# Two-layer transformer with a state-space mixer on one core: head of the mixer in its own program, loops written out, one tile of squares

## Chip, core, metric

One core of a Trainium2 chip. The metric is the device time of one execution in microseconds (us); the time before is a median of three runs. Engines: PE is TensorE (PEld its weight loads), DVE VectorE, ACT ScalarE, POOL GpSimd, SP SyncE, which issues the DMAs.

## What is computed

512 tokens (2 sequences of 256) of width 512, all in float32, pass two layers; the norm has no weights.

```python
x = L0_attn_x
x = x + _L0_attn_ref(_layernorm(x, axis=-1), L0_attn_wq, L0_attn_wk, L0_attn_wv, L0_attn_wo)
x = x + _L0_ffn_ref(_layernorm(x, axis=-1), L0_ffn_W_gate, L0_ffn_W_up, L0_ffn_W_down)
x = x + _L1_attn_ref(_layernorm(x, axis=-1), L1_attn_in_proj_w, L1_attn_conv_w, L1_attn_conv_b, L1_attn_dt_bias, L1_attn_A_log, L1_attn_D, L1_attn_norm_w, L1_attn_out_w)
x = x + _L1_ffn_ref(_layernorm(x, axis=-1), L1_ffn_W_gate, L1_ffn_W_up, L1_ffn_W_down)
```

The first layer's attention has 32 heads of 128 on 8 key-value heads, with rotary tables. The second layer's "attention" is a state-space mixer with 128 heads in 8 groups: gate, x, B, C and a time step dt are projected from the normed tokens; x, B and C pass a convolution of four taps and a silu; `dt = softplus(dt + dt_bias)`, its product with `-exp(A_log)` is summed along the tokens (`cum`), exponentials of differences of `cum` weigh the tokens among each other and a state that is carried on; the result is gated, divided by the root of its mean square in each group, and projected back. Both feed-forwards are `(silu(x Wg) * (x Wu)) Wd` with 1376 inner columns.

## The kernel before

Every product of float32 matrices is three matmuls (helper `product`, L91 to L93): each operand is split in a high part, rounded by ACT, and a low part, the difference, by POOL or DVE. The program is a row of blocks, each with an instruction stream per engine; the engines meet between blocks. Before a step of another engine is used, a stream waits on its semaphore.

In order: inputs; first norm; attention, a loop over key-value heads (seven turns of a `Fori`, an eighth written behind it), whose steps follow a hand-written order; feed-forward f0; norm n2, a block of its own (DVE normalises tile t at L167, PE transposes it at L176, ACT rounds at L182, DVE takes the low part at L186); `mixer_tables`, a block; `mixer`; feed-forward f1.

`mixer_tables` projects dt (24 matmuls into two banks z), softplus on ACT and DVE (L733 to L778), and turns it to tokens (PE L757), multiplies by the rate (DVE L787), sums it along the tokens with a triangle of ones (L762), spreads the last row of each chunk (L766). POOL builds the triangle and masks.

`mixer` first zeroes u, o_hi, o_lo and a part of the exponents in a small block. Then come 16 steps, 8 groups times 2 sequences: a `Fori` of four turns with four steps written out in each. A step has 18 projections `project(n)`, of 12 matmuls each, from weights that SP loads, ACT rounds (L1149) and POOL subtracts (L1061) in a ring of three, and the scan over two chunks of tokens with its output product (`out(w, j)`), which belongs to the step before. PE takes them in a written order:

```python
for n in range(NPROJ - 1):
    project(n)
    if n == 1:
        w.need("tab", 2)
```

Behind project(1) PE transposes the step's cum table (L1496). In each step DVE sums the squares of the gated output in two halves of four tiles (L1557, into square_sum[:, 0] and [:, 1]), four times in a step; PE adds the two halves over the partitions with two matmuls against ones (L1354, L1355) into one column, and POOL takes the root. The counts that streams wait for depend on the loop's variable; the first stage of the mixer loads the first three weights and gives each engine its starting counts (L940, one semaphore increment for each counted name).

`feed_forward` ends with the down projection: seven inner tiles k pass through all four token tiles, then the last four (DR of them) are taken token tile by token tile, behind one wait for the low parts of all eleven tiles (`d_lo_done`, POOL L1840).

## Time and profile before

| | us |
|---|---|
| median of three runs | 3092.75 (3091.22 to 3095.5) |
| the profiled execution | 3087.03 |
| its span | 3085.3 |
| PE busy | 2937.7 |
| DVE, ACT, POOL busy | 1966.3, 1592.0, 1258.5 |
| end of f0 to first projection of the mixer | 58.52 |

The span is the time from the first to the last recorded instruction. A PE matmul that is recorded with 0.39 us starts 0.23 us after the one ahead of it when PE is full, since matmuls overlap; so PE's pace is read from starts, not from lengths. "Idle" in brackets is what the engine waited before an instruction, with the instruction that ended the wait; "issue" is a wait that the profile does not name.

### The profile page before, as it was taken

How to read it: one execution, taken by the hardware profiler on the slowest of the kernel's cores; microseconds unless marked ns; L12 is line 12 of the kernel's file. 1: busy time of each engine (PE TensorE's matmuls, PEld its weight loads, DVE VectorE, ACT ScalarE, POOL GpSimd, SP SyncE). 2: the span in 40 equal slices, each digit the busy share in tenths (PEclk: the TensorE clock that was granted, in tenths of full speed). 3: DMA queues.
4: the chain of work that ended last, by engine and by line, in shares of the span. 5: the costliest groups of instructions: out<-in, count | busy, mean ns of one | idle time of the engine just before them, and what ended most of it. 6: DMA issues, size and time to landing. Idle time of an engine off the chain costs nothing. (4 is left out here: it accounts for less than half of the span.)

```text
span 3085.3 us, 51455 instructions
## 1 busy us (share of the span) xinstructions
PE 2937.7 (95%) x16052; PEld 2358.6 (76%) x16052; DVE 1966.3 (64%) x3120; ACT 1592.0 (52%) x3095; POOL 1258.5 (41%) x973
## 2 busy tenths in 40 slices
PE   5999999999989869999999999999999999999899
PEld 4888888888878747777777777777777777777687
DVE  4666566656754237777668677666776776776651
ACT  3565566556622055655555565565566556555310
POOL 3343333333211134455445445545544544554321
PEclk9999999999989979999999999999999999999999
DMA  1100000000011012211121121121122122211111
GB/s 69 35 34 20 14 34 34 20 14 34 1 48 40 23 46 63 63 54 51 50 71 42 43 83 46 30 87 53 28 73 63 32 61 63 57 48 49 42 47 51
DMA packets 75089, 139.99 MB, mean 45 GB/s; under 512 B 13472, under 2 KB 16800, under 8 KB 73824
## 3 DMA queue, kind: packets, MB, share of 16 engines
q1 hardware_dynamic: 74848, 137.08, 14.8%
q8 instruction: 114, 1.87, 0.2%
q14 instruction: 127, 1.04, 0.1%
HBM read 134.16 MB, written 2.10 MB: 44 GB/s over the span
## 5 line engine op out<-in xcount | busy, mean ns | idle before, releaser
L1061 POOL TENSOR_TENSOR mx_w_lo<-mx_raw,mx_w_hi 128x512 fp32r<-128x512 f32 x291 | 378.6, 1304 | 467.3 <-ACT mx_w_hi L1149 467.3
L381 POOL TENSOR_TENSOR at_by_cos<-at_by_cos,at_by_sin 128x512 f32<-128x512 f32 x80 | 103.5, 1294 | 352.3 <-DVE at_by_sin L524 352.3
L91 PE MATMUL mx_O<-mx_o_hi,mx_u_lo 128*128 128x512 f32 x520 | 218.5, 420 | 11.5 <-POOL mx_u_lo L1051 11.5
L1051 POOL TENSOR_TENSOR mx_u_lo<-mx_u,mx_u_hi 128x512 fp32r<-128x512 f32 x130 | 170.7, 1320 | 97.3 <-ACT mx_u_hi L1141 97.2
L617 ACT ACTIVATE at_prob<-at_score,rope_rows 128x512 f32<-128x512 f32 (+3 forms) x256 | 131.4, 526 | 150.2 <-DVE rope_rows L543 150.2
L93 PE MATMUL mx_O<-mx_o_hi,mx_u_hi 128*128 128x512 f32 x520 | 204.1, 393 | 0.0
L92 PE MATMUL mx_O<-mx_o_lo,mx_u_hi 128*128 128x512 f32 x520 | 204.1, 392 | 0.0
L1616 DVE TENSOR_TENSOR mx_pairs<-mx_A,mx_cb 128x512 f32<-128x512 f32 x256 | 164.4, 684 | 59.3 <-ACT mx_A L1226 39.7
L1149 ACT ACTIVATE mx_w_hi<-mx_raw 128x512 fp32r<-128x512 f32 x291 | 178.1, 624 | 40.7 <-PE mx_A L93 20.6
L1581 DVE SCALAR_TENSOR_TENSOR mx_acc<-mx_A,mx_conv_s,mx_acc 128x511 f32<-128x511 f32 (+2 forms) x192 | 143.4, 747 | 84.7 <-ACT mx_acc L1180 80.1
L1088 POOL TENSOR_TENSOR mx_grown<-mx_grown,mx_skipT 128x512 f32<-128x512 f32 x96 | 120.4, 1276 | 156.2 <-DVE mx_grown L1624 156.2
L91 PE MATMUL mx_A<-keep_xT_hi,mx_w_lo 128*128 128x512 f32 x384 | 158.5, 413 | 25.0 <-POOL mx_w_lo L1061 17.8
L1141 ACT ACTIVATE mx_u_hi<-mx_u 128x512 fp32r<-128x512 f32 x130 | 82.0, 630 | 184.4 <-DVE mx_u L1649 184.4
L1581 DVE SCALAR_TENSOR_TENSOR mx_acc<-mx_Y,mx_conv_s,mx_acc 128x511 f32<-128x511 f32 (+2 forms) x192 | 143.1, 747 | 47.8 <-ACT mx_acc L1180 43.3
L91 PE MATMUL at_proj<-keep_xT_hi,at_wq_lo 128*128 128x512 f32 x384 | 156.2, 407 | 18.2 <-DVE at_by_sin L524 13.6
L1226 ACT ACTIVATE mx_A<-mx_A 128x512 f32<-128x512 f32 x256 | 137.1, 577 | 54.0 <-PE mx_A L1440 53.0
L1557 DVE TENSOR_REDUCE mx_square_sum<-mx_square 128x128 f32<-128x512 f32 x130 | 139.4, 1072 | 39.1 <-ACT mx_square L1146 39.1
L1081 POOL TENSOR_TENSOR mx_x_late<-mx_x_dt,mx_rest_s 128x1024 f32<-128x1024 f32 x48 | 91.4, 1904 | 166.7 <-PE mx_S L1486 87.0
L91 PE MATMUL mx_Y<-keep_xT_hi,mx_w_lo 128*128 128x512 f32 x384 | 154.1, 401 | 0.0
L93 PE MATMUL mx_A<-keep_xT_hi,mx_w_hi 128*128 128x512 f32 x384 | 152.7, 398 | 0.0
L92 PE MATMUL mx_A<-keep_xT_lo,mx_w_hi 128*128 128x512 f32 x384 | 152.4, 397 | 0.0
L93 PE MATMUL at_proj<-keep_xT_hi,at_wq_hi 128*128 128x512 f32 x384 | 151.4, 394 | 0.0
(252 smaller groups left out, 8771.4 us busy)
## 6 DMA issues: line engine op xcount, KB each, us to landing
mx_raw<-in_w_mix SPq DMA_DIRECT2D x355, 256.0 KB, 2.6
rope_stage<-in_w_qkv SPq DMA_DIRECT2D x8, 1536.0 KB, 6.6
f_raw<-in_L_gu SPq DMA_DIRECT2D x18, 512.0 KB, 3.4
rope_stage<-in_w_o SPq DMA_DIRECT2D x8, 1024.0 KB, 5.3
f_d_raw<-in_L_d SPq DMA_DIRECT2D x20, 256.0 KB, 2.9
tables_signs<-mx_parts SPq DMA_DIRECT2D x192, 4.0 KB, 1.8
keep_resid<-in_x SPq DMA_DIRECT2D x1, 2048.0 KB, 8.2
out<-keep_resid SPq DMA_DIRECT2D x8, 256.0 KB, 2.0
```

Of the source, the lines that this page charges most:

```text
L91: pe.matmul(out, w_lo, x_hi, start=first, stop=False, **kw)
L92: pe.matmul(out, w_hi, x_lo, start=False, stop=False, **kw)
L93: return pe.matmul(out, w_hi, x_hi, start=False, stop=last, **kw)
L617: act.activation(prob[:, n % 2, P_AT[t]:P_AT[t] + w], score[bk][:, at:at + w], ACT.Exp, bias=negmax[:, n % 2, t:t + 1], scale=SCALE, accum ...
L1051: pool.tensor_tensor(u_lo[:, m], u[:, m], u_hi[:, m].bitcast(F32), ALU.subtract)\
L1061: pool.tensor_tensor(w_lo[:, n % WS], raw[:, at], w_hi[:, n % WS].bitcast(F32), ALU.subtract)\
L1088: pool.tensor_tensor(grown[:, m], grown[:, m], skipT[:, m, toks(c)], ALU.add).then_inc(q["z_done"], 1)
L1149: act.activation(w_hi[:, n % WS], raw[:, at], ACT.Copy).then_inc(q["w_hi"], 1)
L1226: act.activation(A[n % 2][:], A[n % 2][:], ACT.Exp).then_inc(q["e_done"], 1)
L1557: dve.tensor_reduce(square_sum[:, h], square[:].rearrange("p m t -> p t m"), AX_X, ALU.add)\
L1581: dve.scalar_tensor_tensor(acc[:, ci % 2, t:], bank_of(n)[:, 0:SEQ - t], conv_s[:, ci, 3 - t:4 - t], acc[:, ci % 2, t:], ALU.mult, ALU.add)\
L1616: dve.tensor_tensor(pairs[:, n % PS], A[n % 2][:].rearrange("p (h t) -> p h t", h=4), cb[:, (n // QUADS) % 2].unsqueeze(1).to_broadcast([P ...
```

## The change

(1) The loops over key-value heads (attention) and over groups (mixer) become Python loops: the same steps, written out for every turn; the waits' counts become constants. (2) Norm n2, `mixer_tables` and the zeroing block become the first stage of the mixer's own streams, in its own buffers and banks. On PE the first step's projections 0, 1 and 2 stand behind the dt projection, its turn to tokens and its sums; the transposes of the cum table come after project(2) in the first step. (3) DVE's second reduction takes the first one's result as a fifth tile, so square_sum is one tile and PE has one matmul for it. (4) The last part of the down projection waits for the low parts one by one.

```diff
         def steps(eng, step):
-            with eng.Fori(0, KV - 1) as kv:
+            for kv in range(KV - 1):
                 step(kv, turns(kv, body), False)
             step(KV - 1, turns(KV - 1, final), True)
...
-def mixer(nc, keep, w_mix):
+def mixer(nc, keep, w_mix, w_dt, dt_bias, a_log, conv, norm_w, d_skip):
...
-        square, square_sum = s.sb("square", [P, MT // 2, P]), s.sb("square_sum", [P, 2, P])
+        square, square_sum = s.sb("square", [P, MT // 2 + 1, P]), s.sb("square_sum", [P, P])
...
             if first_stage:
                 first_stage()
-            with eng.Fori(0, GROUPS // 2) as i:
-                for g in (2 * i, 2 * i + 1):
-                    for b in range(BATCH):
-                        body(Step(eng, g, b))
+            for g in range(GROUPS):
+                for b in range(BATCH):
+                    body(Step(eng, g, b))
             if last_stage:
...
+        norm = Norm(s, keep, lambda t: gateT[:, t, :], A + Y)
+        z, soft = (x_dt[:, n].rearrange("p (b t) -> p b t", b=BATCH) for n in range(2))
+        step_a = x_dt[:, 2].rearrange("p (c h) -> p c h", c=CHUNKS)
+        dt_raw = x_dt[:, 3, 0:KT * MH].rearrange("p (k h) -> p k h", k=KT)
+        dt_hi, dt_lo = u_hi[:, 0:KT], u_lo[:, 0:KT]
+        full, upto, last_row, zeros = (skipT[:, 0, n * P:(n + 1) * P] for n in range(4))
+        future, alog, rate = (skipT[:, 1, n * P:(n + 1) * P] for n in range(3))
+        one_hot = skipT[0:96, 4:8].rearrange("p m t -> p (m t)").rearrange("p (h t) -> p h t", h=GH)
+        bias = mean_square
...
+        z_bank, dt_bank, sum_bank, total_bank = S, (T, O), S, (T, O)
...
+            sp.dma_start(dt_raw, w_dt).then_inc(w_loaded, 16)
             for n in range(WS):
                 at = raw_of(1, "next", n)
                 sp.dma_start(raw[:, at], w_mix[n * P:(n + 1) * P, :, :]).then_inc(raw_in[at], 16)
+            sp.dma_start(bias[:], dt_bias).then_inc(rows_loaded, 16)
+            sp.dma_start(alog, a_log.to_broadcast([P, MH])).then_inc(rows_loaded, 16)
+            sp.dma_start(keep["conv"][:], conv).then_inc(tables_loaded, 16)
+            sp.dma_start(keep["norm"][:], norm_w).then_inc(tables_loaded, 16)
+            sp.dma_start(keep["skip"][:], d_skip).then_inc(tables_loaded, 16)
...
+                pool.memset(u[:], 0.0).then_inc(zeroed, 1)
+                norm.root(pool)
+                pool.wait_ge(dt_hi_done, 1)
+                pool.tensor_tensor(dt_lo, dt_raw, dt_hi.bitcast(F32), ALU.subtract).then_inc(dt_lo_done, 1)
                 for n in range(WS):
                     pool.wait_ge(q["w_hi"], NPROJ + n + 1)
                     low_weights(n, raw_of(1, "next", n))
+                pool.memset(full, 1.0).then_inc(blank, 1)
+                pool.memset(zeros, 0.0).then_inc(blank, 1)
+                pool.memset(one_hot, 0.0).then_inc(blank, 1)
...
+                pool.memset(parts[96:99], 1.0).then_inc(row_ones, 1)
...
+            def zero_out(buf, h):
+                act.activation(buf[:, tiles_of(h)].rearrange("p m c -> p (m c)"),
+                               u[:, 0, 0:1].to_broadcast([P, MT // 2 * HID]), ACT.Copy).then_inc(o_zeroed, 1)
+
             def first_stage():
+                act.wait_ge(w_loaded, 16)
+                act.activation(dt_hi, dt_raw, ACT.Copy).then_inc(dt_hi_done, 1)
+                for t in range(ST):
+                    norm.high(act, t)
                 for n in range(WS):
                     at = raw_of(1, "next", n)
                     act.wait_ge(raw_in[at], 16)
                     high_weights(n, at)
+                for t in range(ST, TT):
+                    norm.high(act, t)
+                act.wait_ge(zeroed, 1)
+                zero_out(o_hi, 0)
+                zero_out(o_lo, 0)
+                act.wait_ge(rows_loaded, 32)
+                act.activation(rate, alog, ACT.Exp).then_inc(rate_done, 1)
+                act.wait_ge(z_done, 2)
+                act.activation(soft, z, ACT.Abs).then_inc(soft_done, 1)
+                act.wait_ge(soft_done, 1)
+                act.activation(soft, soft, ACT.Exp, scale=-1.0).then_inc(soft_done, 1)
+                act.wait_ge(soft_done, 2)
+                act.activation(soft, soft, ACT.Ln, bias=1.0).then_inc(soft_done, 1)
+                zero_out(o_hi, 1)
+                zero_out(o_lo, 1)
+                for h in range(2):
+                    act.wait_ge(sum_full, h + 1)
+                    act.activation(chunks(keep["cum"], h), banked(sum_bank[h]), ACT.Copy).then_inc(sum_done, 1)
+                for h in range(2):
+                    act.wait_ge(total_full, h + 1)
+                    act.activation(chunks(keep["total"], h), banked(total_bank[h]), ACT.Copy).then_inc(total_done, 1)
+                act.wait_ge(cast, 3)
...
-                pe.matmul(T[:, 2 * P:2 * P + 1], square_sum[:, 0], ones[:, 0:1], start=True, stop=False)
-                pe.matmul(T[:, 2 * P:2 * P + 1], square_sum[:, 1], ones[:, 0:1], start=False, stop=True)\
+                pe.matmul(T[:, 2 * P:2 * P + 1], square_sum[:], ones[:, 0:1], start=True, stop=True)\
                   .then_inc(q["ss"], 1)
...
+                def dt_tokens():
+                    pe.wait_ge(dt_by_head, 1)
+                    for h in range(2):
+                        for c in range(CH):
+                            mm = pe.transpose(dt_bank[h][:, toks(c)], z[:, h, toks(c)], ident[:])
+                        mm.then_inc(dt_full, 1)
+
+                def sums():
+                    pe.wait_ge(built, 4)
+                    for h in range(2):
+                        pe.wait_ge(a_done, h + 1)
+                        pe.matmul(banked(sum_bank[h]), upto, chunks(step_a, h), start=True, stop=True)\
+                          .then_inc(sum_full, 1)
+
+                def totals():
+                    for h in range(2):
+                        pe.wait_ge(sum_done, h + 1)
+                        pe.matmul(banked(total_bank[h]), last_row, chunks(keep["cum"], h), start=True, stop=True)\
+                          .then_inc(total_full, 1)
+                    pe.wait_ge(total_done, 2)
+                    pe.wait_ge(row_ones, 1)
+                    pe.wait_ge(cast, 3)
+                    pe.wait_ge(o_zeroed, 4)
+
+                first = w.it == 0
                 for n in range(NPROJ - 1):
                     project(n)
-                    if n == 1:
+                    if first and n < 3:
+                        (dt_tokens, sums, totals)[n]()
+                    if n == (2 if first else 1):
                         w.need("tab", 2)
...
+            def first_stage():
+                for t in range(TT):
+                    norm.turn(pe, t)
+                pe.wait_ge(dt_lo_done, 1)
+                for b in range(BATCH):
+                    pe.wait_ge(norm.lo_done, ST * (b + 1))
+                    span = slice(b * SEQ, (b + 1) * SEQ)
+                    for k in range(KT):
+                        mm = product(pe, z_bank[b][:], dt_hi[:, k], dt_lo[:, k], xT_hi[:, k, span], xT_lo[:, k, span],
+                                     k == 0, k == KT - 1)
...
                 w.need("sq", 2 * j + h + 1)
-                w.after("ss", j)
-                dve.tensor_reduce(square_sum[:, h], square[:].rearrange("p m t -> p t m"), AX_X, ALU.add)\
+                if h == 0:
+                    dst, terms = square[:, MT // 2], MT // 2
+                else:
+
+                    w.need("sq_sum", 2 * j + 1)
+                    w.after("ss", j)
+                    dst, terms = square_sum[:], MT // 2 + 1
+                dve.tensor_reduce(dst, square[:, 0:terms].rearrange("p m t -> p t m"), AX_X, ALU.add)\
                    .then_inc(q["sq_sum"], 1)
 
             def mean(w, j):
...
+            def first_stage():
+                norm.add_eps(dve)
+                for b in range(BATCH):
+                    for t in range(ST * b, ST * b + ST):
+                        norm.normalise(dve, t)
+                    for t in range(ST * b, ST * b + ST):
+                        norm.low(dve, t)
+                dve.wait_ge(rows_loaded, 32)
+                for b in range(BATCH):
+                    dve.wait_ge(z_full, b + 1)
+                    dve.tensor_scalar(z[:, b], z_bank[b][:], bias[:], None, ALU.add).then_inc(z_done, 1)
+                dve.wait_ge(soft_done, 3)
+                dve.wait_ge(z_done, 2)
...
+                dve.scalar_tensor_tensor(z, z, 0.0, soft, ALU.max, ALU.add).then_inc(dt_by_head, 1)
...
+                dve.wait_ge(tables_loaded, 48)
+                dve.wait_ge(sum_done, 2)
+                dve.wait_ge(total_done, 2)
...
-            pe.wait_ge(d_lo_done, FT)
             pe.wait_ge(h_lo_done, BATCH * FT)
             for t in range(TT):
                 for k in range(FT - DR, FT):
+                    if t == 0:
+                        pe.wait_ge(d_lo_done, k + 1)
                     mm = down(k, t)
...
-        layernorm(nc, keep, "n2", False)
...
-            mixer_tables(nc, keep, *(a[n] for n in ("w_dt", "dt_bias", "a_log", "conv", "norm", "d_skip")))
-            mixer(nc, keep, a["w_mix"])
+            mixer(nc, keep, *(a[n] for n in ("w_mix", "w_dt", "dt_bias", "a_log", "conv", "norm", "d_skip")))
```

PE at the head of the mixer, before: dt's last product, the turn to tokens (L757), the sums (L762), the totals (L766), then the block's end and project(0).

```order
L93 MATMUL dt_z<-keep_xT_hi,dt_w_hi 128x512
L757 MATMUL dt_dt<-keep_ident,dt_z 128x128 x8
L762 MATMUL dt_sum<-dt_step_a,dt_upto 128x512 x2
L766 MATMUL dt_total<-tables_cum,dt_last_row 128x512 x2
L67 UNCONDITIONAL_BRANCH
L1342 UNCONDITIONAL_BRANCH
L943 UNCONDITIONAL_BRANCH
L91 MATMUL mx_A<-keep_xT_hi,mx_w_lo 128x512
L92 MATMUL mx_A<-keep_xT_lo,mx_w_hi 128x512
```

And in the change, where z lies in bank S and dt in T and O (the last dt product, then project(0), the turn to tokens L1424, project(1), the sums L1431, project(2), the totals L1437, the cum table's transposes L1454):

```order
L93 MATMUL mx_S<-keep_xT_hi,mx_u_hi 128x512
L91 MATMUL mx_A<-keep_xT_hi,mx_w_lo 128x512
L92 MATMUL mx_A<-keep_xT_lo,mx_w_hi 128x512
...
L1424 MATMUL mx_T<-keep_ident,mx_x_dt 128x128 x4
L1424 MATMUL mx_O<-keep_ident,mx_x_dt 128x128 x4
L91 MATMUL mx_A<-keep_xT_hi,mx_w_lo 128x512
...
L1431 MATMUL mx_S<-mx_x_dt,mx_skipT 128x512 x2
L91 MATMUL mx_Y<-keep_xT_hi,mx_w_lo 128x512
...
L1437 MATMUL mx_T<-tables_cum,mx_skipT 128x512
L1437 MATMUL mx_O<-tables_cum,mx_skipT 128x512
L1454 MATMUL mx_T<-keep_ident,mx_cum_s 96x128 x4
```

Three projections have moved up among the tables' products, and no branch lies between them.

ACT at the same place, before: the softplus' last function, the copies of cum and total (L740, L743), the zeroing (L989), the first weights (L1149).

```order
L737 ACTIVATE dt_soft<-dt_soft 128x1024
L740 ACTIVATE tables_cum<-dt_sum 128x512 x2
L743 ACTIVATE tables_total<-dt_total 128x512 x2
L989 ACTIVATE mx_o_hi<-mx_u 128x2048
L989 ACTIVATE mx_o_lo<-mx_u 128x2048
...
L1149 ACTIVATE mx_w_hi<-mx_raw 128x512 x3
L1141 ACT_TABLE_LOAD
L1141 ACTIVATE mx_u_hi<-mx_u 128x512
```

And in the change, from the start of its first stage: dt's weights, four token tiles of the norm, the first three mixer weights, four tiles, half of the zeroing (L1236), exp(A_log), then the softplus:

```order
L1241 ACTIVATE mx_u_hi<-mx_x_dt 128x512
L182 ACTIVATE keep_xT_hi<-mx_A 128x4x128 x2
L182 ACTIVATE keep_xT_hi<-mx_Y 128x4x128 x2
L1051 ACTIVATE mx_w_hi<-mx_raw 128x512 x3
L182 ACTIVATE keep_xT_hi<-mx_A 128x4x128 x2
...
L1236 ACTIVATE mx_o_hi<-mx_u 128x2048
L1236 ACTIVATE mx_o_lo<-mx_u 128x2048
L1254 ACTIVATE mx_skipT<-mx_skipT 128x128
L1256 ACTIVATE mx_x_dt<-mx_x_dt 128x1024
```

The rounding of the first three weights now stands ahead of the softplus instead of behind the zeroing.

## Rows read from the trace of the kernel before

**Rows 1.** The page, busy times of PE, PEld, DVE, ACT, POOL, with shares and counts.
```profile
PE 2937.7 (95%) x16052; PEld 2358.6 (76%) x16052; DVE 1966.3 (64%) x3120; ACT 1592.0 (52%) x3095; POOL 1258.5 (41%) x973
```

**Rows 2.** Windows: start:end length, busy (count) of PE, PEld, DVE, ACT, POOL; PEclk, DMA share, GB/s.
```profile
200.00:300.00 100.00, 95.98 (x535) 83.05 (x534) 62.24 (x118) 58.41 (x149) 36.94 (x29) 1.00 0.07 26
1250.00:1350.00 100.00, 99.78 (x586) 76.91 (x585) 68.58 (x103) 55.39 (x98) 49.58 (x39) 1.00 0.15 41
...
1069.83:1128.35 58.52, 23.04 (x73) 16.30 (x73) 19.45 (x37) 22.48 (x26) 14.60 (x16) 0.68 0.09 24
1046.90:1050.30 3.40, 3.40 (x10) 2.64 (x9) 0.27 (x1) 0.00 (x0) 0.00 (x0) 0.50 0.00 0
1566.38:1572.50 6.12, 6.12 (x14) 4.77 (x15) 3.34 (x8) 0.61 (x2) 2.46 (x2) 0.50 0.30 91
```

**Rows 3.** Timeline of PE between the feed-forward and the mixer: start, length.
```profile
1074.91 3.68 PE L176 MATMUL n_turned<-keep_ident,n_normed 128*128 128x128 f32 x16 [5.09 <-DVE n_normed L167]
...
1088.71 0.79 PE L91 MATMUL dt_z<-keep_xT_hi,dt_w_lo 128*128 128x512 f32 x1 [6.90 <-POOL dt_w_lo L706]
...
1096.84 0.39 PE L93 MATMUL dt_z<-keep_xT_hi,dt_w_hi 128*128 128x512 f32 x1
1103.88 1.97 PE L757 MATMUL dt_dt<-keep_ident,dt_z 128*128 128x128 f32 x8 [6.65 <-DVE dt_z L778]
1107.32 3.75 PE L762 MATMUL dt_sum<-dt_step_a,dt_upto 128*128 128x512 f32 x4 [1.47 <-DVE dt_step_a L787]
1110.86 2.32 PE L766 MATMUL dt_total<-tables_cum,dt_last_row 128*128 128x512 f32 x4
1128.35 0.79 PE L91 MATMUL mx_A<-keep_xT_hi,mx_w_lo 128*128 128x512 f32 x1 [15.16 <-POOL mx_w_lo L1061]
```

**Rows 4.** Timeline of DVE there, and DVE's semaphore increments (line L940): count, ns, first and last.
```profile
1074.31 3.74 DVE L167 TENSOR_SCALAR n_normed<-keep_resid,keep_meanvar,keep_rstd 128x512 f32<-128x512 f32 x8 [1.75 <-POOL keep_rstd L161]
...
L940 DVEq EVENT_SEMAPHORE  x17: 21/21/21, 1123.2 to 1124.7; - x17
```

**Rows 5.** PE's transposes of the decay table, once in each step: group, timeline.
```profile
L1496 PE MATMUL mx_T<-keep_ident,mx_cum_s x64: 270/273/273, 1135.7 to 2770.2; 128*96 128x128 f32 x64
...
1243.99 0.60 PE L1496 MATMUL mx_T<-keep_ident,mx_cum_s 128*96 128x128 f32 x4
...
1351.72 0.60 PE L1496 MATMUL mx_T<-keep_ident,mx_cum_s 128*96 128x128 f32 x4
```

**Rows 6.** PE at the mixer loop's three returns.
```profile
1566.38 0.79 PE L91 MATMUL mx_A<-keep_xT_hi,mx_w_lo 128*128 128x512 f32 x1 [4.22 <-issue]
...
2003.87 0.49 PE L91 MATMUL mx_A<-keep_xT_hi,mx_w_lo 128*128 128x512 f32 x1 [2.69 <-issue]
...
2438.44 0.49 PE L91 MATMUL mx_A<-keep_xT_hi,mx_w_lo 128*128 128x512 f32 x1 [2.63 <-POOL mx_w_lo L1061]
```

**Rows 7.** PE and POOL at a step's last square sum; the page's row of DVE's reduction.
```profile
1674.60 0.36 PE L1355 MATMUL mx_T<-tables_ones,mx_square_sum 128*128 128x1 f32 x2
1674.82 0.48 PE L91 MATMUL mx_O<-mx_o_hi,mx_u_lo 128*128 128x512 f32 x1
...
1677.50 0.49 PE L91 MATMUL mx_A<-keep_xT_hi,mx_w_lo 128*128 128x512 f32 x1
...
1676.08 1.29 POOL L1061 TENSOR_TENSOR mx_w_lo<-mx_raw,mx_w_hi 128x512 fp32r<-128x512 f32 x1
...
L1557 DVE TENSOR_REDUCE mx_square_sum<-mx_square 128x128 f32<-128x512 f32 x130 | 139.4, 1072 | 39.1 <-ACT mx_square L1146 39.1
```

**Rows 8.** PE where the first feed-forward's down projection turns.
```profile
1043.08 0.39 PE L93 MATMUL f_bank<-f_d_hi,f_hT_hi 128*128 128x512 f32 x1
1045.58 0.50 PE L91 MATMUL f_bank<-f_d_hi,f_hT_lo 128*128 128x512 f32 x1 [2.11 <-POOL f_d_lo L1840]
```

**Rows 9.** DMA queues from 150 to 770 us (all of them), then one from 1140 to 1560.
```profile
q1 hardware_dynamic: 4032, 15.73, 7.3%
...
q8 instruction: 20, 0.33, 0.3%
```

191 lines of the change are left out of this document (50 added, 141 removed).

## Prediction

> **What bounds the kernel now.** I read the page's busy times first: PE is busy 2937.7 us of 3085.3 (95%), DVE 64%, ACT 52%, POOL 41% [rows 1]. So PE's own work is the bound nearly everywhere, and a gain must come from PE's idle time, from PE work that goes away, or from a higher clock. The windows show where PE is idle: inside the mixer's loop it is busy 99.8%, in attention 96%, and between feed-forward f0 and the mixer's first projection 23.04 of 58.52 us, at a granted clock of 0.68 [rows 2]. The timeline of PE there names what it waits for: the norm (5.09), the low part of dt's weights (6.90), the softplus (6.65), and, longest, 15.16 us until the mixer's first weights are split [rows 3]. Then I looked for gaps in the mixer: three, at the returns of its `Fori` [rows 6]. A last one is in the down projection [rows 8]. The sum is made against the profiled execution, 3087.03 us; it lies 5.7 below the median of 3092.75, so I take the differences from the median. What a measurement can tell from no change is about 0.2%, 6 us.
>
> **The down projection.** PE stands 2.11 us for the eleventh low part [rows 8], although the first products of token tile 0 (k = 7, 8, 9) need only those before it. They are 9 matmuls of 0.23 = 2.1 us, and the start-to-start gap there is 2.50: with waits one by one the 9 fill it all but 0.2. Two feed-forwards, 2 x 2.1 = 4.2. Behind the stall the clock is 0.50 for 3.40 us [rows 2]; at full clock the same matmuls take half, so 1.6 more in f0. I take **5.8**; bounds 4.2 (the clock dips anyway) and 7.5 (both layers).
>
> **The loops.** The cum transposes come once in a step, so their pitch is the step's time. From step 1 to step 2 it is 1351.72 - 1243.99 = 107.7 (to the other group), and from step 0 to step 1 1243.99 - 1135.7 = 108.3 [rows 5]. 16 steps have 15 pitches: 8 x 108.26 + 7 x 107.72 = 1620.1. The group's first and last start are 1634.5 apart, of which 0.3 is the last one's place within its own step. What is left, 1634.2 - 1620.1 = **14.0**, belongs to the three returns: PE gaps of 4.22, 2.69 and 2.63 [rows 6], and behind the first 6.12 us at clock 0.50 [rows 2], where the same 14 matmuls would take 3.2. In straight code these steps follow each other as steps 0 and 1 do, where nothing stands. Bounds: 9.5 (the gaps alone) and 14.0. For attention's loop I count nothing: its turns were at 96% with gaps that data end, and the six returns there are not among them. The trace has no instruction packet at all from 150 to 770, only data on the first queue [rows 9]: the loop's code stayed where it was. Straight, it must be brought in, as the mixer's already is [rows 9]; PE was 99.8% busy with that. Cost nothing, hidden by the running ahead of the fetch; if the cover fails, see the last rival.
>
> The Trainium skill, "Advanced Engine Details and Errata", section Control Flow Timing, gives a compare-and-branch about 108 ns; three of them would be an estimate of 0.3, and the trace disagrees with that as the price of a return, with 4.22, 2.69 and 2.63. The Trainium skill, "Runtime: NRT & Kernel Launch", section Instruction fetch mechanics, says that a taken branch out of the fetched window forces a fetch of its target while straight code crosses from block to block mostly hidden; the mixer's gaps agree with it.
>
> **The squares.** L1355's two matmuls go. From their start to the next product it is 1674.82 - 1674.60 = 0.22 [rows 7], and this comes 64 times, 4 in a step. But the fourth of a step stands ahead of project(0), whose weights POOL has split at 1676.08 + 1.29 = 1677.37, and PE starts at 1677.50 [rows 7]: PE arrives 0.2 earlier and waits for POOL. So 3 x 16 x 0.224 = 10.8, and 0.2 for the last call behind the steps: **11.0**; bounds 0 (some chain on DVE or ACT bounds the step's pace too) and 14.6 (all 65). DVE's second reduction goes from 4 to 5 tiles, from 1.07 by 5/4 to 1.34 us [rows 7], 64 x 0.27 = 17 us of DVE. DVE is busy 68.6% there [rows 2]; hidden. If it were not, each square sum comes 0.27 later and the 11 us are gone.
>
> **The head.** I walk the new order with the old durations.
> - DVE makes its 17 counts (1.6 us from first to last [rows 4]) ahead of the norm now, so tile 0 is normalised at 1074.31 + 1.6 = 1075.9 and the first transpose starts at 1076.5 (before 1074.91 [rows 3]). POOL's zeroing of u fits in these 1.6.
> - DVE takes four tiles (3.74/2), their low parts, then four: the last transposes end about 1085.7. The dt weights, loaded at the block's start, are split by then, so the 6.90 us wait [rows 3] is gone.
> - The z products follow: 24 x 0.23 = 5.6, and 1.2 for a clock that has still to rise. Last z start 1092.4 (before 1096.84).
> - From there to the turn to tokens it was 1103.88 - 1096.84 = 7.04 [rows 3], the chain DVE, ACT (three functions, a table load), DVE. It stays: 1099.4. PE fills 2.8 of it with project(0).
> - Turn 2.0, project(1) 2.8 at full clock and 4.6 at the lower: sums at 1105, where data would allow 1099.4 + 3.44 [rows 3] = 1102.8. Sums 1.75, project(2) 2.8, totals at 1109.6; their data would be ready at 1105 + 3.54 [rows 3] = 1108.5. Totals 1.75, the copy by ACT and the tables by DVE 1.7: the cum transposes stand at 1113.0, with three projections done.
> - Before, they stood at 1135.7 with two done, so 1138.5 is the same state. 1138.5 - 1113.0 = 25.5, less 1.5 since ACT's first taps, in a queue with what is left of the zeroing, are now later than PE at its first transpose of B: **24**.
>
> Bounds: 13, if the clock stays at its lower level through all of it (60 matmuls x 0.2 = 12 more, 1.2 of which are counted), and 28, if it is high from the first product and ACT is not late. In the old head the clock was 0.68 as a mean, after idle stretches of 5 to 7 us [rows 2, 3]; in the new one the longest idle stretch is 4 us. I take a value nearer to the upper end since half the products behind the old stall of 6.90 ran at the lower level, and that stall goes.
>
> **Sum.** 5.8 + 14.0 + 11.0 + 24 = 54.8. 3087.0 - 54.8 = 3032.2 for the profiled execution, 3092.75 - 54.8 = 3038 for the median.
>
> **Rivals.**
> - *More is given back*: the fourth square sum pays too (3.6), the down projection is worth 7.5, the head 28: 54.8 + 3.6 + 1.7 + 4 = 64, 3029. For it: constant counts spare every engine a register operation at each wait, so POOL and ACT, which hand over to PE, may come earlier. Against it: PE is at its pace already. Chance 0.2, 3026 to 3030.
> - *The head stays cold*: 13 instead of 24, 3049. For it: the stretches with waits have never had a full clock; against it: three projections now fill the waits. 0.13.
> - *The squares pay nothing*: the step's pace is set by a chain through DVE (five tiles) or ACT: 3038 + 11 = 3049. Against it DVE's 68.6% and ACT's 55.4% [rows 2]. 0.07.
> - *The returns cost only a branch*: the gaps of 4.22, 2.69, 2.63 are late weights (the third names POOL [rows 6]) and come in straight code too; of the 14.0 nothing is gained, and it ends at 3038 + 14.0 = 3052. Against it: twelve other boundaries of the same steps have no such gap. By the rule of Control Flow Timing in the Trainium skill's "Advanced Engine Details and Errata" it would go this way. 0.04.
> - *The change doesn't do what it says*: the projections stand between the tables' products, but some wait in the written order (the weights behind ACT's rounding of the norm, say) holds PE until the old time; head 0, 3062. 0.03.
> - *Slower: straight attention starves.* Its code must now be fetched. In the mixer one packet of the eighth queue comes for each 420/20 = 21 us [rows 9], in which PE takes 21 x 11.7 = 246 matmuls and weight loads [rows 2]. Attention has 10.7 in a microsecond [rows 2], so a block each 23 us, 27 blocks in 620 us. If each cost what a return does, 2.69 to 4.22 [rows 6], that is 73 to 114 more: net 18 to 59 slower, 3111 to 3152. It decides from 55/2.7 = 20 blocks that stall. For it: attention has data waits already, and five engines would fetch at once. Against it: the mixer's 20 blocks in 420 us cost PE nothing. 0.05.
>
> **How the numbers follow.** My forecast, 3030 to 3044 around 3038, has 0.47; with the rivals 0.2, 0.13, 0.07, 0.04, 0.03 and 0.05 all but 0.01 is given, which I leave to no change. The likeliest gives the time, 3038. The range goes down to 3024, under the case of more, and up to 3057, over the cold head, the squares and the branch; outside lie the blocked head, starved attention, and sums of two misses, some 0.15. Faster 0.94, same 0.01, slower 0.05.
>
> **What would show it.** Right: pitches of the cum transposes of 107.0 to 107.6 at all fifteen places and no gap above 1 us at step 4, 8 or 12; one start-to-start of 0.22 less at each square sum, but not ahead of project(0); no PE gap at the down projection's turn; the cum transposes at about 43.6 us behind f0's last product (before 66.3). Wrong: the clock between f0 and the cum transposes under 0.7 (then the head term is 13); a pitch that is still 108.3 with L1355 gone (squares); gaps with no releaser every 23 us in attention (starvation); a gap at step 4 in straight code (it was late weights).

## The result and the profile after

The changed kernel took 3040.94 us (median of four runs, 3039.8 to 3042.85) against 3091.98 of the kernel before, run beside it (3084.91 to 3095.5): 51 us less, ratio 0.9845, 95% interval 0.9833 to 0.9856. Forecast were 3038 (3024 to 3057). The kernel before has been measured at medians of 3087.3 to 3087.7 since, the changed one at 3040.62, so the distance is 47 to 51 us; the median of 3092.75 that the forecast started from lay some 5 above these later ones. The two profiled executions, 3087.03 and 3042.85, lie 44.2 apart in their spans. Where that is follows from the starts of PE's first and last product of each part:

| part, us between starts of PE's products | before | after |
|---|---|---|
| span's start to attention's first | 31.75 | 32.85 |
| attention | 836.87 | 838.42 |
| attention's last to f0's last | 200.81 | 197.41 |
| f0's last to the cum transposes of step 1 | 174.56 | 157.36 |
| cum transposes of step 1 to those of step 15 | 1525.87 | 1499.79 |
| to f1's first | 119.51 | 118.61 |
| f1 | 191.81 | 192.57 |

The page of the changed kernel, span and busy times (the row beside [rows 1]):

```profile
span 3041.1 us, 44054 instructions
...
PE 2924.1 (96%) x15922; PEld 2342.7 (77%) x15922; DVE 2014.8 (66%) x3120; ACT 1582.6 (52%) x3091; POOL 1258.6 (41%) x973
```

PE is 13.6 us less busy, DVE 48 more. By its groups 14.1 of these 48 are the reductions (17 were forecast), 14.0 attention's scalings of rope_rows (128x4), 5.7 the normalising. The last two are the same number of operations of the same size as before, and take longer; the normalising is read below. The windows (columns as in [rows 2]) of the head up to the cum transposes, of attention, and of a stretch in the mixer:

```profile
1069.08:1117.00 47.92, 28.74 (x109) 22.09 (x110) 25.26 (x33) 23.74 (x29) 18.10 (x18) 0.79 0.15 46
200.00:300.00 100.00, 96.40 (x530) 83.44 (x529) 64.52 (x119) 57.06 (x142) 37.05 (x30) 0.98 0.07 27
1223.00:1323.00 100.00, 99.97 (x573) 77.55 (x572) 69.80 (x101) 55.69 (x97) 46.22 (x36) 1.00 0.17 46
```

The head's clock is 0.79 where the old one had 0.68; the mixer has no idle PE. The cum transposes, now line L1454, as the group and in steps 1 and 2 (beside [rows 5]):

```profile
L1454 PE MATMUL mx_T<-keep_ident,mx_cum_s x64: 270/272/286, 1117.0 to 2726.2; 128*96 128x128 f32 x64
...
1226.04 0.60 PE L1454 MATMUL mx_T<-keep_ident,mx_cum_s 128*96 128x128 f32 x4
...
1332.91 0.60 PE L1454 MATMUL mx_T<-keep_ident,mx_cum_s 128*96 128x128 f32 x4
```

The pitch is 106.9 where it was 107.7 (to the other group), and 107.35 where it was 108.3; all fourteen behind step 1 have one or the other, so nothing stands at steps 4, 8 and 12. The down projection's turn in f0, beside [rows 8]: the first part's last product, the next one of token tile 0, and, below, the first product of the eleventh inner tile (96 rows), which waits for the eleventh low part:

```profile
1042.44 0.40 PE L93 MATMUL f_bank<-f_d_hi,f_hT_hi 128*128 128x512 f32 x1
1042.68 0.39 PE L91 MATMUL f_bank<-f_d_hi,f_hT_lo 128*128 128x512 f32 x1
...
1048.04 0.40 PE L93 MATMUL f_bank<-f_d_hi,f_hT_hi 128*128 128x512 f32 x1
1048.49 0.50 PE L91 MATMUL f_bank<-f_d_hi,f_hT_lo 96*128 96x512 f32 x1
```

No gap is left: 0.24 us from the first part to the second, and at the eleventh tile 0.45 from start to start, 0.2 more than PE's pace. The timeline of PE in the head, beside [rows 3]:

```profile
1068.68 0.40 PE L93 MATMUL f_bank<-f_d_hi,f_hT_hi 96*128 96x512 f32 x1
1076.66 1.97 PE L176 MATMUL mx_A<-keep_ident,mx_gateT 128*128 128x128 f32 x8 [7.58 <-DVE mx_gateT L167]
...
1083.17 0.66 PE L176 MATMUL mx_A<-keep_ident,mx_gateT 128*128 128x128 f32 x4 [2.84 <-DVE mx_gateT L167]
1084.57 1.11 PE L176 MATMUL mx_A<-keep_ident,mx_gateT 128*128 128x128 f32 x4 [0.74 <-DVE mx_gateT L167]
1088.01 1.97 PE L176 MATMUL mx_Y<-keep_ident,mx_gateT 128*128 128x128 f32 x8 [2.33 <-DVE mx_gateT L167]
1089.63 0.78 PE L91 MATMUL mx_S<-keep_xT_hi,mx_u_lo 128*128 128x512 f32 x1
...
1095.58 0.39 PE L93 MATMUL mx_S<-keep_xT_hi,mx_u_hi 128*128 128x512 f32 x1
...
1102.63 1.11 PE L1424 MATMUL mx_T<-keep_ident,mx_x_dt 128*128 128x128 f32 x4 [3.94 <-DVE mx_x_dt L1752]
...
1108.86 1.88 PE L1431 MATMUL mx_S<-mx_x_dt,mx_skipT 128*128 128x512 f32 x4
...
1113.34 1.02 PE L1437 MATMUL mx_T<-tables_cum,mx_skipT 128*128 128x512 f32 x2
...
1116.98 0.61 PE L1454 MATMUL mx_T<-keep_ident,mx_cum_s 128*96 128x128 f32 x4 [1.76 <-DVE mx_cum_s L1649]
...
1132.13 0.63 PE L1343 MATMUL mx_T<-keep_ident,mx_bT 128*128 128x128 f32 x4 [0.63 <-DVE mx_mean_square L1539]
```

It was forecast, counted from f0's last product (1068.68 here), that the first transpose starts after 7.1 (it is 7.98), z after 16.3 (20.95), its last product after 23.0 (26.9), the turn to tokens after 30.0 (33.95), the cum transposes after 43.6 (48.30). The rows show where: before the second four token tiles are turned, PE waits 2.84, 0.74 and 2.33 us for DVE's normalise (L167). These are DVE's rows:

```profile
1075.13 2.84 DVE L167 TENSOR_SCALAR mx_gateT<-keep_resid,keep_meanvar,keep_rstd 128x512 f32<-128x512 f32 x4 [1.75 <-POOL keep_rstd L161]
...
1081.61 6.80 DVE L167 TENSOR_SCALAR mx_gateT<-keep_resid,keep_meanvar,keep_rstd 128x512 f32<-128x512 f32 x4
```

POOL's rows beside them, and DVE's eight operations as a group (least, median, longest ns):

```profile
1081.56 4.08 POOL L936 TENSOR_TENSOR mx_w_lo<-mx_raw,mx_w_hi 128x512 fp32r<-128x512 f32 x3 [5.24 <-ACT mx_w_hi L1051]
1085.59 0.20 POOL L1007 MEMSET mx_skipT<- 128x128 f32 x1
...
1085.88 1.80 POOL L1009 MEMSET mx_skipT<- 96x2048 f32 x1
...
L167 DVE TENSOR_SCALAR mx_gateT<-keep_resid,keep_meanvar,keep_rstd x8: 528/1003/3518, 1075.1 to 1087.9; 128x512 f32<-128x512 f32 x8
```

The four operations of the second half take 6.80 us, where eight took 3.74 in [rows 4]. They run from 1081.61 to 1088.41; POOL's three splits and its memsets run from 1081.56 to 1087.68 without a gap. In the group the median of eight is 1003 ns and the longest 3518.

And attention's DMA queues from 150 to 770 us, beside [rows 9]:

```profile
q1 hardware_dynamic: 4032, 15.73, 7.1%
q8 instruction: 26, 0.43, 0.3%
```

The straight loop fetches: 26 packets on the eighth queue where there was none (27 blocks were estimated), and PE is busy 96.4% of the window, as before.

### The profile page after: what moved, and what is told of

Same layout as the page of the kernel before. It is cut to its first block and busy times, and to the rows that moved or that the text cites. A ratio compares the mean times of both kernels' runs of the same rounds, so it can differ in the third digit from the quotient of the medians.

```text
span 3041.1 us, 44054 instructions
## 1 busy us (share of the span) xinstructions
PE 2924.1 (96%) x15922; PEld 2342.7 (77%) x15922; DVE 2014.8 (66%) x3120; ACT 1582.6 (52%) x3091; POOL 1258.6 (41%) x973
## 5 line engine op out<-in xcount | busy, mean ns | idle before, releaser
L92 PE MATMUL at_proj<-keep_xT_lo,at_wq_hi 128*128 128x512 f32 x384 | 150.5, 392 | 0.0
```

What stands on the lines that cost most here:

```text
L92: pe.matmul(out, w_hi, x_lo, start=False, stop=False, **kw)
```

## Experiments

Each was run in five rounds beside the kernel before (medians 3087.70 for the first four, 3087.67 for the next four, 3087.28 for the last four). The parts of their profiled executions, as in the table above:

| run | median us | attention | to f0's last | to step 1 | steps 1 to 15 | to f1 | f1 |
|---|---|---|---|---|---|---|---|
| before | 3087.70 | 836.87 | 200.81 | 174.56 | 1525.87 | 119.51 | 191.81 |
| e1 mixer's loop | 3069.70 | 835.87 | 200.71 | 174.16 | 1509.60 | 119.33 | 191.79 |
| e2 attention's loop | 3088.33 | 838.81 | 200.80 | 171.49 | 1525.50 | 119.51 | 191.79 |
| e3 squares | 3076.71 | 836.67 | 200.74 | 174.22 | 1517.22 | 118.37 | 191.81 |
| e4 down waits | 3076.46 | 835.69 | 197.08 | 173.53 | 1523.76 | 119.47 | 189.73 |
| e9 all but the head | 3056.02 | 839.30 | 197.46 | 170.91 | 1499.73 | 118.47 | 191.12 |
| e5 the change again | 3040.62 | 838.17 | 197.12 | 157.87 | 1499.60 | 118.55 | 189.70 |
| e10 change, one down wait | 3048.64 | 839.50 | 199.55 | 156.60 | 1499.92 | 119.80 | 194.98 |
| e8 change, no fill | 3041.18 | 838.36 | 197.12 | 157.97 | 1499.80 | 118.39 | 189.75 |
| e6 change, norm in one | 3034.64 | 838.88 | 197.43 | 151.03 | 1499.80 | 118.59 | 189.75 |
| e7 change, POOL waits | 3035.11 | 838.77 | 197.26 | 150.34 | 1499.77 | 118.63 | 192.58 |
| e11 e6, sums first | 3034.80 | 839.11 | 197.41 | 148.11 | 1500.18 | 119.82 | 191.37 |
| e12 e11, port free | 3030.93 | 838.56 | 197.41 | 147.69 | 1499.92 | 118.52 | 189.72 |

A part with the same code and the same waits still differs between executions: f1 with the one-by-one waits by up to 3 us (189.7 to 192.6), attention by 1.3. The profiled records show the clock at its lower level for 101.7 us in all before and between 72.5 and 105.3 in the others, in short stretches at places that move. The changed kernel itself has 88.5 us of it in the execution of 3042.85 and 72.6 in e5's of 3039.73.

**e1, the mixer's loop alone.**

```diff
-            with eng.Fori(0, GROUPS // 2) as i:
-                for g in (2 * i, 2 * i + 1):
-                    for b in range(BATCH):
-                        body(Step(eng, g, b))
+            for g in range(GROUPS):
+                for b in range(BATCH):
+                    body(Step(eng, g, b))
```

> The kernel before with the mixer's group loop alone written out; head, squares, attention and down projection as before. Forecast's theory: the three stretches at steps 4, 8 and 12 vanish, every pitch of the cum transposes is 107.7 or 108.3, time 14 us shorter than before (12 to 15). Rival, the price of a return is only the branch and the gaps are late weights: pitches of 110 to 115 at steps 4, 8 and 12 stay, time within 2 us of before. Second rival, constant counts speed every hand-over: pitches below 107.6 everywhere, over 18 us shorter.

Ratio 0.9947 (0.9933 to 0.9960), 18.0 us less. PE's timeline at the first old return (L1495 are the cum transposes of steps 3 and 4, and between them the last product of step 3 and the first one of step 4's project(0)):

```profile
1458.36 0.60 PE L1495 MATMUL mx_T<-keep_ident,mx_cum_s 128*96 128x128 f32 x4
...
1559.30 1.09 PE L1466 MATMUL mx_Y<-mx_pairs,mx_x_dt 128*64 128x128 f32 x16
1560.34 0.50 PE L91 MATMUL mx_A<-keep_xT_hi,mx_w_lo 128*128 128x512 f32 x1
...
1565.95 0.60 PE L1495 MATMUL mx_T<-keep_ident,mx_cum_s 128*96 128x128 f32 x4
```

No gap at 1560.34, where [rows 6] has 4.22, and the pitch is 1565.95 - 1458.36 = 107.6, where the kernel before has 114.8. From step 1 to 15 it is 16.3 less: 14.0 for the returns as forecast, and 2.3 more, since every pitch is 0.1 to 0.25 shorter. The rest of the 18.0 lies in parts that the edit doesn't touch, 1.0 of it in attention. The rival of late weights falls. The second rival is partly right: the pitches do shorten, though not below 107.6 everywhere (they are 107.6 and 108.0), and that gives a sixth of what the returns give. That it comes from the constant counts is inferred, since the edit takes away loop and registers at once; a measured piece of it stands at e3.

The returns aren't a fixed price either: in profiles of kernels that keep the loop the three cost 4.3, 4.4 and 4.7 us (e2), 5.8, 2.4 and 5.7 (e3), 2.8, 4.5 and 4.5 (e4), where the kernel before has 7.1, 2.7 and 4.2.

**e2, attention's loop alone.**

```diff
-            with eng.Fori(0, KV - 1) as kv:
+            for kv in range(KV - 1):
```

> The kernel before with attention's loop alone written out. Forecast's theory: PE's time from the first attention product to f0's first product is the same within 1 us, time within 3 us of before. Rival from the trace of the changed kernel, where attention came out 2.2 us longer: small new waits, 2 to 4 us longer. Last rival of the prediction, starvation: gaps without a releaser every 23 us, over 20 us longer.

Ratio 0.9999 (0.9990 to 1.0008). Neither gain nor loss in the time. In the parts there is more to see. Attention takes 835.7 to 836.9 us in the four kernels with its loop and 838.2 to 839.5 in the ten without, and the two ranges don't meet; so the 1.9 us of this profile are more than scatter, and the expectation of "the same within 1 us" missed. From one key-value head to the next PE's starts are 102.2 apart with the loop and 101.8 written out, 0.4 shorter. But the turns that a low stretch of the clock makes 1.6 longer are one of seven with the loop and three of seven without, and attention's mean granted clock is 0.987 to 0.988 with it, 0.979 to 0.982 without. Why it is lower is not shown. In e2 as a whole this is made up for between f0's last product and step 1, where the code is that of the kernel before and takes 171.49 against 174.56, at a higher clock (0.73 against 0.69 up to the cum transposes). Starvation, the slower rival of the prediction, falls: the packets come, and no turn shows a wait for them.

**e3, the squares alone.**

```diff
-                pe.matmul(T[:, 2 * P:2 * P + 1], square_sum[:, 0], ones[:, 0:1], start=True, stop=False)
-                pe.matmul(T[:, 2 * P:2 * P + 1], square_sum[:, 1], ones[:, 0:1], start=False, stop=True)\
+                pe.matmul(T[:, 2 * P:2 * P + 1], square_sum[:], ones[:, 0:1], start=True, stop=True)\
                   .then_inc(q["ss"], 1)
...
-                dve.tensor_reduce(square_sum[:, h], square[:].rearrange("p m t -> p t m"), AX_X, ALU.add)\
+                dve.tensor_reduce(dst, square[:, 0:terms].rearrange("p m t -> p t m"), AX_X, ALU.add)\
```

> The kernel before with one tile of square sums alone (second reduction over five tiles, one matmul). Forecast's theory: three square sums of a step pay 0.22 each and the one ahead of project(0) does not, pitches 107.05 and 107.6, time 11 us shorter. Rival A, all four pay, since POOL's split comes earlier too: pitches 106.85 and 107.37, 14 us shorter. Rival B, DVE's 17 us of added reduction bind: under 5 us shorter.

Ratio 0.9965 (0.9952 to 0.9979), 11.0 less. That it is the forecast to the tenth is luck, as the interval is 6.5 to 14.8 us. The cum transposes as a group and those of steps 1 and 2:

```profile
L1495 PE MATMUL mx_T<-keep_ident,mx_cum_s x64: 270/272/273, 1135.6 to 2760.7; 128*96 128x128 f32 x64
...
1243.18 0.60 PE L1495 MATMUL mx_T<-keep_ident,mx_cum_s 128*96 128x128 f32 x4
...
1350.28 0.60 PE L1495 MATMUL mx_T<-keep_ident,mx_cum_s 128*96 128x128 f32 x4
```

Pitches of 107.6 from the group's first start, 1135.6, and of 107.1 (1350.28 - 1243.18): 0.66 and 0.63 below the kernel before, three times 0.22. The fourth does not pay. PE's project(0) at a boundary of steps, in this kernel and in the change, with POOL's split ahead of it in the change:

```profile
1672.96 0.49 PE L91 MATMUL mx_A<-keep_xT_hi,mx_w_lo 128*128 128x512 f32 x1 [0.25 <-POOL mx_w_lo L1061]
```

```profile
1541.57 0.50 PE L91 MATMUL mx_A<-keep_xT_hi,mx_w_lo 128*128 128x512 f32 x1 [0.16 <-POOL mx_w_lo L936]
...
1540.24 1.27 POOL L936 TENSOR_TENSOR mx_w_lo<-mx_raw,mx_w_hi 128x512 fp32r<-128x512 f32 x1
```

PE arrives there 0.22 earlier than before and waits 0.25 for POOL; the distance from the start of the step's last product (mx_Y<-mx_pairs,mx_x_dt) to project(0) is 0.29 in the kernel before, 0.51 here, 0.21 in e1, and 0.43 in the change. Between POOL's end and PE's start lie 0.13 in the kernel before and here at every boundary but the loop's returns, and 0.05 in e1 and the change (1541.57 - 1540.24 - 1.27 = 0.06). So written out, with constant counts, a hand-over is 0.08 shorter, and rival A falls: in the change, too, only three pay, and its pitches of 106.9 and 107.35 are those three (0.67) and what e1 gave (0.1 to 0.25). From step 1 to 15 that makes 14.0 + 14 x 0.67 + 2.3 = 25.7, measured 26.1.

**e4, the down projection's waits alone.**

```diff
-            pe.wait_ge(d_lo_done, FT)
             pe.wait_ge(h_lo_done, BATCH * FT)
             for t in range(TT):
                 for k in range(FT - DR, FT):
+                    if t == 0:
+                        pe.wait_ge(d_lo_done, k + 1)
```

> The kernel before with the one-by-one waits of the down projection alone. Forecast's theory: PE's gap of 2.11 at the turn of each down projection vanishes and the low clock behind the first one too: 5.8 us shorter (4.2 to 7.5). Rival: the gap moves to the eleventh tile's product and nothing is won, within 1 us of before.

Ratio 0.9965 (0.9952 to 0.9979), 11.2 less, twice the forecast. But in its own two places the table shows 200.81 - 197.08 = 3.7 and 191.81 - 189.73 = 2.1, in sum the forecast 5.8. The rest is spread over parts whose code is the same (1.2 in attention, 1.0 at step 1, 2.1 in the steps, there at the loop's returns), and there the records show fewer low stretches of the clock, 86.1 us against 101.7. It isn't this execution's luck: the five executions have a mean granted clock of 0.985 or 0.986, and 13 of the 15 of the kernel before beside them 0.983 or 0.984, the other two 0.985. So the surplus belongs to this kernel; how the edit brings it about is not shown.

**e5, the change again.**

> The changed kernel itself, as the measure for the three that follow, since the kernel before has given medians from 3087.7 to 3092.0. Expected 3041 within 2 us.

3040.62 (3039.73 to 3042.18), ratio 0.9853 (0.9837 to 0.9869).

**e6, DVE normalises all eight tiles before the first low part.**

```diff
-                for b in range(BATCH):
-                    for t in range(ST * b, ST * b + ST):
-                        norm.normalise(dve, t)
-                    for t in range(ST * b, ST * b + ST):
-                        norm.low(dve, t)
+                for t in range(TT):
+                    norm.normalise(dve, t)
+                for t in range(TT):
+                    norm.low(dve, t)
```

> The changed kernel with DVE normalising all eight token tiles before the first low part, as the norm block did, so that the second four are done before POOL splits the mixer's first weights. Theory of the port: DVE's normalise is held while POOL works in the same memory (durations of 1.5, 1.5 and 3.5 us instead of 0.53), so here at most the first is long; z starts 16 to 17 us behind f0's last product instead of 20.95, time 3 to 5 us shorter than the changed kernel. Rival, the late z comes from the low parts' chain through PE and ACT: z starts within 1 us of 20.95 and nothing is won.

3034.64, 6.0 under e5 (3 to 5 were expected), and z starts 14.0 behind f0's last product (16 to 17 expected). DVE's normalise as a group (least, median, longest ns):

```profile
L167 DVE TENSOR_SCALAR mx_gateT<-keep_resid,keep_meanvar,keep_rstd x8: 531/534/1471, 1076.1 to 1080.2; 128x512 f32<-128x512 f32 x8
```

One of eight is long, the one beside POOL's split of dt's weights. DVE's order changed here too, so this run alone doesn't tell the port from the order; e7 does.

**e7, POOL's first three splits wait.**

```diff
+                pool.wait_ge(norm.normed_done, TT)
                 for n in range(WS):
                     pool.wait_ge(q["w_hi"], NPROJ + n + 1)
```

> The changed kernel with POOL's split of the first three weights waiting until the eighth tile is normalised; DVE's order as in the change. Theory of the port: the second four normalise at 0.53 each although order and data are the same, z starts about 4 us earlier, time 3 to 5 us shorter. Rival, these operations are slow for another reason (their buffers, their place in the order): 1.5 to 3.5 us each as before, no gain.

3035.11, 5.5 under e5, again above the 3 to 5 expected. DVE's second four and the group:

```profile
1081.74 1.91 DVE L167 TENSOR_SCALAR mx_gateT<-keep_resid,keep_meanvar,keep_rstd 128x512 f32<-128x512 f32 x4
...
L167 DVE TENSOR_SCALAR mx_gateT<-keep_resid,keep_meanvar,keep_rstd x8: 536/540/1473, 1075.3 to 1083.1; 128x512 f32<-128x512 f32 x8
```

The order of DVE is that of the change, its data and buffers too; only POOL stands still, and 6.80 us become 1.91. Both runs reach step 1 some 7 us earlier (151.03 and 150.34 against 157.87). The rivals (the low parts' chain, the buffers) fall: it is POOL that holds DVE up. The other way round it is little, 1.45 us for a split beside it instead of 1.27 to 1.31. The kernel before had the sign of it in a group that the prediction did not read, the table copies of the mixer's steps (least, median, longest ns):

```profile
L1667 DVE TENSOR_SCALAR mx_conv_s<-tables_conv x8: 176/732/1284, 1125.6 to 2660.3; 128x50 f32 x8
```

Eight operations of one shape, from 176 to 1284 ns. Adding a wait to POOL made the kernel faster. The Trainium skill, "SBUF — State Buffer", section "SBUF: two separate sides", calls the port pair that Vector and GpSimd share an exclusive lock, which one of them holds for a whole instruction; the trace agrees, with 1.47 us for a 0.53 us operation beside one of POOL's of 1.26. The 3.52 us show more: that operation lay beside a split and three memsets without a gap, and did not get in between them.

Not every operation of DVE is held. L186, which reads PSUM, takes 0.67 to 0.69 us with and without POOL at work. Nor is a sum over SBUF: the reductions of the squares in the kernel before, 85 of them beside POOL, all lie between 1.02 and 1.08. A subtraction of two SBUF tiles in the feed-forwards is (0.69 alone, up to 2.91 beside POOL):

```profile
L1557 DVE TENSOR_REDUCE mx_square_sum<-mx_square x130: 1018/1074/1084, 1131.4 to 2875.8; 128x128 f32<-128x512 f32 x130
...
L1946 DVE TENSOR_TENSOR f_hT_lo<-f_h,f_hT_hi x44: 689/693/2911, 890.8 to 3017.7; 128x512 fp32r<-128x512 f32 x40, 96x512 fp32r<-96x512 f32 x4
```

**e8, the three projections behind the totals.**

```diff
+                if first:
+                    dt_tokens()
+                    sums()
+                    totals()
                 for n in range(NPROJ - 1):
                     project(n)
-                    if first and n < 3:
-                        (dt_tokens, sums, totals)[n]()
```

> The changed kernel with the first three projections behind the totals instead of among the tables' products. Forecast's theory: they hide 2.8 of the softplus, 2.8 of the sums' and 2.8 of the totals' waits, so 6 to 9 us longer than the changed kernel. Rival, PE's clock is the price: without them the clock between f0 and the cum transposes falls and more than 9 us are lost; or ACT is what binds behind them, and under 4 us are lost.

3041.18, the same as e5, and 157.97 against 157.87 to step 1. The forecast's theory (6 to 9 longer) falls; the last of its rivals, that ACT binds behind the projections and under 4 us are lost, is the one whose number held. PE's rows (totals, cum transposes of step 0) and ACT's first operation on what the latter wrote:

```profile
1110.67 1.06 PE L1437 MATMUL mx_T<-tables_cum,mx_skipT 128*128 128x512 f32 x2
...
1121.67 0.60 PE L1456 MATMUL mx_T<-keep_ident,mx_cum_s 128*96 128x128 f32 x4
...
1122.31 0.59 ACT L1151 ACTIVATE mx_parts<-mx_T 96x512 bf16<-96x512 f32 x1 [2.38 <-PE mx_T L1456]
```

Counted from f0's last product the totals start 42.4 behind it here and 45.2 in e5 (1110.67 - 1068.30, 1113.34 - 1068.17), the cum transposes 53.4 here and 48.8 there. So the fill does bring PE 4.6 us ahead at the cum transposes, and loses it again within the first step, which takes 109.06 us with it and 104.60 without. In e8 ACT waits for PE's late cum transposes, 2.38 us. In the change they are early, and what holds up there begins behind the totals. The changed kernel's rows of DVE, POOL and ACT:

```profile
1116.53 1.26 DVE L1643 TENSOR_SCALAR mx_conv_s<-tables_conv 128x50 f32<-128x50 f32 x1
...
1119.05 1.26 DVE L1643 TENSOR_SCALAR mx_total_s<-tables_total 128x64 f32<-128x64 f32 x1
1120.24 1.04 DVE L1533 TENSOR_REDUCE mx_square<-mx_square 128x128 f32<-128x512 f32 x1
...
1116.45 2.55 POOL L926 TENSOR_TENSOR mx_u_lo<-mx_u,mx_u_hi 128x512 fp32r<-128x512 f32 x2 [20.59 <-ACT mx_u_hi L1043]
...
1121.31 0.63 ACT L1048 ACTIVATE mx_square<-mx_u 128x512 f32<-128x512 f32 x1 [2.65 <-DVE mx_square L1533]
```

ACT's next square waits 2.65 us for DVE's reduction; DVE comes late to it because three copies of small tables (8 to 64 columns) take 1.25 us each beside POOL's low parts; in the head before, such a copy took 0.2. ACT's taps, B's silu and PE's transpose of B (1132.13, above) stand behind that in their queues. B's silu starts 55.9 us behind f0's last product in e8 and 55.7 in the change: two different waits that come out alike. No run removes these three, so their price is argued from the rows.

**e9, all but the head.** The kernel before with the edits of e1 to e4 together.

> The kernel before with both loops written out, one tile of squares and the one-by-one waits; norm, tables and zeroing stay in blocks of their own. Its distance to the changed kernel (3040.6) is the head's price. The trace of the change says the head gives 16.5 us, so 3057. Forecast's term was 24: 3065. Rival, the single parts' medians simply add (18.0 + 11.0 + 11.2 of 3087.7) and the head is worth only 7: 3047.5, which would mean that the gain of 11.2 from the down projection's waits is not won twice. Pitches of the cum transposes: 106.9 and 107.35 as in the change, if all four square sums pay once the counts are constants.

3056.02, ratio 0.9891 (0.9876 to 0.9906). So the head is worth 3056.02 - 3040.62 = 15.4 us, near the 16.5 read from the trace, and the four parts in company 31.3, of 39.6 for their sum alone. Between e9 and e5 the way to step 1 shortens by 170.91 - 157.87 = 13.0; what the two profiles differ by beyond that is mostly attention (1.1) and f1 (1.4), whose code is the same in both. The way to step 1 itself is 3.6 shorter in e9 than before, where squares and counts explain 0.9 of it; the rest goes with a higher clock in the old head, 0.73 against 0.69. So the head's price is 13.0 to 16.3 by the place, depending on which old head it is held against.

**e10, the change with the single wait of the down projection.** The first two lines of e4's diff the other way round.

> The changed kernel with the single wait ahead of the down projection's last part put back. Forecast's theory: 5.8 longer than the changed kernel, 3046.4. Rival from the run of this part alone, which gave 11.2: 3051.8. Rival, the clock's low stretches move and give it back: under 3 longer.

3048.64, 8.0 over e5, between the forecast's 5.8 and the 11.2 of the part alone. The two waits are back as they were:

```profile
1050.28 0.50 PE L91 MATMUL f_bank<-f_d_hi,f_hT_lo 128*128 128x512 f32 x1 [2.12 <-POOL f_d_lo L1851]
...
3020.05 0.50 PE L91 MATMUL f_bank<-f_d_hi,f_hT_lo 128*128 128x512 f32 x1 [2.12 <-POOL f_d_lo L1851]
```

f0 gives 2.4 of it, f1 5.3 (of which the stall is 2.1), the last step 1.3. In f0 it is thus little more than the stall, where e4 showed 3.7, and in f1 more than e4's 2.1: the time for the low clock does not keep to the stall's place. The part above the two stalls goes with 96.9 us of low level against 72.6.

**e11, e6 with sums and totals first.**

```diff
-                    if first and n < 3:
-                        (dt_tokens, sums, totals)[n]()
+                    if first and n == 0:
+                        dt_tokens()
+                        sums()
+                        totals()
```

> The changed kernel with the norm in one (as in the run that gave 3034.6) and with the sums and totals straight behind the turn to tokens, so that only project(0) is among the tables' products. Theory: the first step is bound by ACT's chain, which begins behind the totals' copy; projections 1 and 2 ahead of the sums and totals made that 2.7 us later and won nothing. Totals' copy 2.5 to 3 us earlier, time 2 to 3 us under 3034.6. Rival: PE needs the projections there, 2 to 5 us over 3034.6.

3034.80, no gain in the median over e6, though the trace has the forecast 2.9 us at step 1 (148.11 against 151.03). It is lost again at the end: to f1 1.2 and f1 1.6 longer, at a low clock (83.0 us of low level against 72.5). The profile supports the theory of ACT's chain; the time does not confirm it.

**e12, e11 with POOL's split of dt's weights waiting too.**

```diff
                 pool.wait_ge(dt_hi_done, 1)
+                pool.wait_ge(norm.normed_done, TT)
                 pool.tensor_tensor(dt_lo, dt_raw, dt_hi.bitcast(F32), ALU.subtract).then_inc(dt_lo_done, 1)
```

> The kernel of the run before this one with POOL's split of dt's weights waiting for the eighth normalised tile. Theory of the port: the first normalise falls from 1.47 to 0.53 us and everything behind it comes 0.9 earlier, time 0.9 shorter. Rival: the first one is long for another reason and stays at 1.47.

3030.93 (3029.97 to 3032.36), ratio to the kernel before 0.9812 (0.9798 to 0.9825), the fastest of all: 9.7 under the change. DVE's normalise as a group:

```profile
L167 DVE TENSOR_SCALAR mx_gateT<-keep_resid,keep_meanvar,keep_rstd x8: 540/541/545, 1075.5 to 1078.7; 128x512 f32<-128x512 f32 x8
```

All eight are short now, and the first transpose starts 0.9 earlier (1076.11 - 1069.05 = 7.06 behind f0's last product, 7.98 in e11), as expected. At step 1 only 0.4 of this is left. The other 3 us are in the last parts, which the edit doesn't touch and where e11 had the low clock. But all five executions have a granted clock of 0.988, where e11's have 0.986 or 0.987, so they come with this kernel; how is not shown.

## Why the prediction was right, and where it was not

The sign, the size (54.8 forecast, 47 to 51 measured) and the range held. That 3038 lies within 3 us of 3040.94 is partly luck: the forecast started some 5 us too high, and the terms missed in both directions, the head by 8 to 11 too much, loops and waits by some too little. Between the two profiled executions 44.2 were gained of the 54.8. The terms:

- **Down projection, 5.8.** The stalls, 4.2, are gone as forecast. In its own places e4 shows 3.7 + 2.1, but e10 shows 2.4 in f0, so the 1.6 for the clock behind the first stall doesn't come every time. As a difference of medians 11.2 alone and 8.0 in the change; the surplus goes with the clock elsewhere, which the prediction had priced only behind the stall.
- **Loops, 14.0.** The three returns gave that, all of it. Under-sized by 2.3: every pitch is 0.1 to 0.25 shorter too, of which 0.08 is one hand-over from POOL to PE; the constant counts are the likely cause. The prediction had it as the ground of a rival only. Attention's loop: nothing in the time, as forecast, but as the sum of shorter turns and a lower clock, not because nothing changed.
- **Squares, 11.0.** Three of four pay for the reason given, in the change as well, 0.63 to 0.66 a step. The 11.0 of the medians has an interval of 6.5 to 14.8.
- **Head, 24.** Measured 15.4 (e9 against e5; 13.0 to 16.3 by the place); the prediction's main miss. The step that failed is "DVE takes four tiles (3.74/2), their low parts, then four: the last transposes end about 1085.7". It took the duration from a stretch in which POOL stood still [rows 4] and placed it beside POOL's splits of the mixer's weights, which the change had moved there. It measured 6.80 instead of 1.9. z was 4.7 late, and e6 and e7, which part the two engines, gained 6.0 and 5.5. With POOL kept off, e7's way to step 1 is 174.56 - 150.34 = 24.2 shorter than the profile before: less 0.9 for squares and counts in step 0, nearly the forecast 24 (against e9's old head it is 20.6).
- **The fill.** The prediction let projections 0 to 2 fill waits, and took 1.5 off for ACT being late behind them. e8 shows that the fill as a whole wins nothing: what PE does sooner it waits for later, in the first step. 1.5 was too little by the rest of the miss, about 3. The rows name operations of DVE that POOL holds up, and an order that puts ACT's start behind two projections; for the order e11's profile gives 2.9 at step 1, which its median doesn't confirm, and the former has no run of its own here.
- **The clock of the head** was 0.79, above the 0.7 under which the cold rival would have held. Its lower bound of 13 was near the measured 15.4, but for another reason.
